# The steps of the recurrence phase: other work in each step, and another order on TensorE

**Trace summary.** How to read it: one execution, slowest core, us unless ns; L and a number is a source line. 1 busy time by engine, 2 the same in 40 slices (tenths; PEclk the granted TensorE clock), 3 DMA queues, 4 the chain that set the end, 5 groups by cost and what they waited for, 6 DMA issues and landing times.

```text
span 1174.9 us, 18839 instructions
## 1 busy us (share of the span) xinstructions
PE 1106.6 (94%) x5557; PEld 592.5 (50%) x5557; DVE 880.4 (75%) x1168; ACT 620.1 (53%) x958; POOL 467.9 (40%) x467
## 2 busy tenths in 40 slices
PE   3889888889899999999999999989999999999998
PEld 1667666667655444444444444434444444444443
DVE  5789888888987657564646555699887888878883
ACT  5698898897886333333333333354544554344530
POOL 2788888798312322332323234602211231113211
PEclk9999999999999999999999999999999999999999
DMA  7334545532168999988898979986777777777752
GB/s 286 114 141 178 214 158 199 205 141 83 73 170 231 299 297 326 285 269 276 243 295 235 301 238 283 244 313 247 257 250 255 286 262 243 247 271 285 243 193 107
DMA packets 196388, 271.55 MB, mean 231 GB/s; under 512 B 83024, under 2 KB 148608, under 8 KB 194560
## 3 DMA queue, kind: packets, MB, share of 16 engines
q1 hardware_dynamic: 196352, 271.12, 70.0%
HBM read 151.54 MB, written 100.66 MB: 215 GB/s over the span
## 4 chain that ended last, share of the span: by engine, by line
PE 70%; issue 7%; DVE 7%; POOL 7%; ACT 5%; DMA 2%; SPq 1%; ACTq 0%; DVEq 0%; POOLq 0%
PE psum L1780 28%; PE psum L1811 26%; PE psum L1724 4%; PE psum L1824 4%; POOL arena L636 2%; DVE arena L1094 2%; PE psum L1632 2%; DVE bns L1147 2%; PE psum L1628 1%; POOL arena L652 1%; PE psum L1655 1%; PE psum L1659 1%; DMA arena<-arena 1%; POOL arena L624 1%; ACT arena L816 1%
## 5 line engine op out<-in xcount | busy, mean ns | idle before, releaser
L1780 PE MATMUL psum<-arena 128*128 128x512 bf16 x1776 | 383.6, 379 | 0.0
L1811 PE MATMUL psum<-arena 128*128 128x512 f16 x1520 | 331.2, 379 | 1.9 <-ACT arena L1059 1.5
L1780 PEld LDWEIGHTS psum<-arena 128*128 128x128 bf16 x1776 | 173.8, 98 | 209.3
L1021 ACT ACTIVATE arena<-psum,cols,sc 128x1024 f32<-128x1024 f32 x111 | 133.7, 1204 | 253.5 <-PE psum L1780 248.7
L1811 PEld LDWEIGHTS psum<-arena 128*128 128x128 f16 x1520 | 148.5, 98 | 181.9 <-ACT arena L1059 2.4
L1390 DVE TENSOR_REDUCE hmax<-arena 128x1024 f32 (+1 forms) x111 | 134.4, 1218 | 130.3 <-ACT arena L1021 129.9
L759 POOL TENSOR_TENSOR arena<-arena 128x1024 f32<-128x1024 f32 x32 | 85.9, 2697 | 287.2 <-DMA arena<-x_spill 279.9
L1042 ACT ACTIVATE arena<-arena,one 128x1024 f32<-128x1024 f32 x125 | 152.5, 1237 | 82.2 <-DMA arena<-h_spill 79.6
L1094 DVE TENSOR_TENSOR_SCAN arena<-dec,psum 128x511 f32<-128x511 f32 x126 | 145.4, 1199 | 0.0
L1472 DVE TENSOR_SCALAR arena<-arena 128x1024 f16<-128x1024 f32 x128 | 113.1, 887 | 40.0 <-ACT arena L1042 39.9
L1632 PE MATMUL psum<-identf,arena 128*128 128x128 f32 x512 | 73.4, 288 | 36.5 <-POOL arena L636 19.1
(11 more groups left out here) (172 smaller groups left out, 1342.7 us busy)
## 6 DMA issues: line engine op xcount, KB each, us to landing
arena<-h_spill SPq DMA_DIRECT2D x128, 512.0 KB, 4.6
h_spill<-arena SPq DMA_DIRECT2D x112, 512.0 KB, 4.3
arena<-in_L_ffn_w_dram SPq DMA_DIRECT2D x36, 512.0 KB, 4.9
arena<-in_ctx_dram SPq DMA_DIRECT2D x16, 1024.0 KB, 11.8
x_spill<-arena SPq DMA_DIRECT2D x8, 2048.0 KB, 6.6
arena<-x_spill SPq DMA_DIRECT2D x32, 512.0 KB, 5.3
out_dram<-arena SPq DMA_DIRECT2D x30, 512.0 KB, 2.7
arena<-in_x_dram SPq DMA_DIRECT2D x7, 2048.0 KB, 8.0
```

What stands on the lines that cost most here:

```text
L1021: nc.scalar.activation(HST[slot].rearrange("p (a s) -> p a s", a=2), psum[:, 2 * (slot % 2):2 * (slot % 2) + 2, :], ACT.Gelu, scale=sc1[:, ...
L1780: last = nc.tensor.matmul(bank(2 * (slot % 2) + h), W1S[jj][:, c, :], xqT(2 * tg_ + h)[:, c, :], start=(c == 0), stop=(c == NC - 1))
L1811: last = nc.tensor.matmul(bank(k), lhs[:, i, :], rhs[:, i, :], start=(i == 0 and not onto), stop=(i == KH - 1), skip_group_check=onto)
```

**Timings so far.**

| what | value |
|---|---|
| median time | 1176.4 us |
| the profiled execution | 1176.73 us, span 1174.9 us, granted clock 0.99 |
| busy over the span | PE 94%, DVE 75%, ACT 53%, POOL 40% |
| VectorE scans, line 1094 | 126, mean 1199 ns |
| ScalarE scaling the numerator's term, line 863, 30 to 300 us | 29, mean 699 ns |
| ScalarE waiting for the denominator's product (line 846 for 1628), 30 to 300 us | 31.2 us |
| GpSimd waiting for the reciprocal (line 652 for 849), 30 to 300 us | 30.6 us |

**Reference program.**

```python
def wkv(time_decay, time_first, k, v):      # k = layernorm(x), v = ctx; (8, 512, 1024)
    w = -jnp.exp(time_decay); u = time_first
    def step(carry, kv_t):
        aa, bb, pp = carry
        kt, vt = kv_t
        ww = u + kt
        q = jnp.maximum(pp, ww)
        e1 = jnp.exp(pp - q); e2 = jnp.exp(ww - q)
        y_t = (e1 * aa + e2 * vt) / (e1 * bb + e2)
        ww2 = pp + w
        q2 = jnp.maximum(ww2, kt)
        e1b = jnp.exp(ww2 - q2); e2b = jnp.exp(kt - q2)
        return (e1b * aa + e2b * vt, e1b * bb + e2b, q2), y_t
    ...   # scan over the 512 positions

x = x + tanh(g_xattn[0]) * wkv(time_decay, time_first, layernorm(x), ctx)
x = x + tanh(g_ffn[0]) * ffn(layernorm(x), w1, b1, w2, b2)   # int8-quantised, 1024 -> 4096 -> 1024, gelu
```

**Modification.** The steps whose numerator's term goes by ScalarE and GpSimd are 2, 4, 6, 7 in place of 0, 2, 5, 7. The maximum of tile 0 moves from step 4 to 5. GpSimd's second pair of products exp(k)v for the next batch goes ahead of the diagonal matrix of step 6 in place of behind it. ScalarE's sums, squares and reciprocal root for the next batch move from steps 0, 1, 2 to 1, 2, 3. VectorE takes the statistics of one tile in each of steps 0, 1, 2 in place of one in 0 and two in 1. On TensorE, den_add of a step goes ahead of the transposes for the next step. The instructions themselves and their number per batch stay.

```diff
--- before.py
+++ after.py
@@ -273,7 +273,7 @@
 
         RAMP_GELU = G0 * NTB
         LAST = NB - 1
-        BY_POOL = (0, 2, 5, 7)
+        BY_POOL = (2, 4, 6, 7)
 
         HT = T // 2
 
@@ -302,7 +302,7 @@
 
         X2_PER = 16
         X2_SQUARE = {3: (0,), 4: (1,), 6: (2, 3)}
-        X2_MAX = {4: (0,), 6: (1,), 7: (2, 3)}
+        X2_MAX = {5: (0,), 6: (1,), 7: (2, 3)}
         AHEAD = 2
         WARM_X = 46
 
@@ -659,6 +659,8 @@
 
                 def batch(b, gen, gen_next, par, first, last):
                     for s in range(NC):
+                        if s == 6 and not last:
+                            ekv(b + 1, gen_next, 1 - par, 0, (2, 3))
                         if not (last and s >= NC - 2):
                             diag(NC * b + s + 1, (s + 1) % NC)
                         if by_pool(s, last):
@@ -669,8 +671,8 @@
                             x2_mean(b - 1)
                         if s == 3 and not last:
                             x_coefs(b + 1, 1 - par)
-                        if s in (5, 6) and not last:
-                            ekv(b + 1, gen_next, 1 - par, 0, (2 * s - 10, 2 * s - 9))
+                        if s == 5 and not last:
+                            ekv(b + 1, gen_next, 1 - par, 0, (0, 1))
                         if last and s == NC - 1:
                             divide_halves()
                         else:
@@ -863,17 +865,20 @@
                     nc.scalar.activation(TERM[:, term_at(s), :], bank(2 * (s % 2)), ACT.Identity, scale=eu[:, s:s + 1]
                                          ).then_inc(num_act, 1)
 
-                def within(b, par, s, first, last):
+                def within(b, gen_next, par, s, first, last):
 
                     def other():
                         if s == 0:
                             exp_k(b, par, 1, (2,))
                         elif s == 1 and not last:
+                            x_sums(b + 1, gen_next, 1 - par, ACT_TILES)
+                        elif s == 2 and not last:
                             x_squares(b + 1, 1 - par, ACT_TILES)
-                        elif s == 2 and not last:
-                            x_rsqrt(b + 1, 1 - par)
-                        elif s == 3 and not first:
-                            x2_mean(b - 1)
+                        elif s == 3:
+                            if not first:
+                                x2_mean(b - 1)
+                            if not last:
+                                x_rsqrt(b + 1, 1 - par)
                         elif s in (4, 5) and not last:
                             exp_k(b + 1, 1 - par, 0, (2 * s - 8,))
                         elif s == 6 and not first:
@@ -894,11 +899,9 @@
                             y_out(b, 2)
                             reciprocal_halves()
                         else:
-                            reciprocal(NC * b + s, s, within(b, par, s, first, last))
+                            reciprocal(NC * b + s, s, within(b, gen_next, par, s, first, last))
                         if s == 0:
                             exp_k(b, par, 1, (3,))
-                        if s == 0 and not last:
-                            x_sums(b + 1, gen_next, 1 - par, ACT_TILES)
                         if s in (4, 5) and not last:
                             exp_k(b + 1, 1 - par, 0, (2 * s - 7,))
                         if s == 7 and not last:
@@ -1190,10 +1193,9 @@
                             scan_halves()
                         else:
                             scan(b, n, s)
-                        if s < 2 and not last:
-                            for t in DVE_TILES[s:s + 1 + s]:
-                                last_bn = x_bn(b + 1, gen_next, 1 - par, t)
-                            if s:
+                        if s in DVE_TILES and not last:
+                            last_bn = x_bn(b + 1, gen_next, 1 - par, s)
+                            if s == DVE_TILES[-1]:
                                 x_moments(last_bn, 1 - par, DVE_TILES)
                         if last and 1 <= s <= G0:
                             prep_w1a(s - 1)
@@ -1662,12 +1664,12 @@
 
                 def batch(b, par, first, last):
                     for s in range(NC):
+                        if not (last and s == NC - 1):
+                            den_add(NC * b + s, s)
                         if s < NC - 1:
                             kv_transpose(b, par, s + 1)
                         elif not last:
                             kv_transpose(b + 1, 1 - par, 0)
-                        if not (last and s == NC - 1):
-                            den_add(NC * b + s, s)
                         if s > 1:
                             y_product(b, NC * b + s - 2, s - 2)
                         elif not first:
```

**Estimate beforehand.** Engine loops and VectorE's longer steps were taken to bound each batch: 33.1 us of loops, about 34.6 with VectorE, up to 35.6 with ScalarE, against 34.8; over 7 boundaries -1.4 to +5.6 us, forecast +0.6, so 1177.0 us (1168.0 to 1185.0).

**After the run.** The edit hardly moved the run time (+0.26%).

The changed kernel took 1179.09 us (median of 10 runs, 1177.05 to 1183.22) against 1176.32 us before (median of 10, 1174.47 to 1178.33): a ratio of 1.0026, 95% interval 1.0015 to 1.0038. The profiled execution took 1178.62 us, with a span of 1176.8 us.

What follows compares the result with a forecast made beforehand.

Steps and rivals of the forecast that it cites:

- Each step becomes one loop over the engines: Recurrence phase: transposes for step s+1 stand behind den_add of s, which waits for the scan of s; loops of 3.4 to 4.35 us.
- The loop lengths: Steps of a batch: four loops of 4.35 us, three of 4.1 and one of 3.4 make 33.1 us.
- VectorE's longer steps: Steps 0, 1 and 7, about 4.4, 4.4 and 4.9 us, exceed their loops and bring a batch to about 34.6 us.
- up to 1 us for ScalarE ahead of step 7: Between steps 6 and 7 ScalarE has some 5 us of work ahead of the term of 7, adding up to 1 us.
- What the boundary gives: Batch boundary: less GpSimd work ahead of it and den_add done inside TensorE's wait save 1.5 to 2 us a batch.
- The batch time of before: Recurrence phase of the kernel before: 34.8 us from one batch's first transposes to the next's.
- 7 like boundaries: Batch change counted over 7 boundaries: -1.4 to +5.6 us in all, upper end discounted, forecast +0.6 us.
- The total: Whole kernel: 1177.0 us, range 1168.0 to 1185.0; slower by over 0.2% 0.38, within 0.2% 0.26.
- The way to the other side: If VectorE, about 31.5 us of work a batch, ends last: batch 33.3 us, kernel about 1166 us; faster by over 0.2% 0.36.

**Why the prediction was right in its time, and what it left out.**

**The main cause.** The change consists of two halves that pull against each other. The evened steps alone (everything in the diff but the order on TensorE) made the kernel faster by 13 us (1163.56 against 1176.77 us); den_add ahead of the transposes costs 15.5 us on top of them (1179.09 against 1163.56), and 11 us by itself (1187.78 against 1176.77). Which of the moved items gives the 13 us was not tested one by one. The difference of the halves is 2.3 us; measured directly, against the kernel before timed beside it (1176.32 us), it was 2.8. What the order does is close a ring of waits. In the changed kernel TensorE's den_add waited 38.1 us for VectorE's scans (4.0 before), ScalarE's scaled term 39.6 us for the transposes behind den_add (11.5 before), and VectorE 25.6 us for that term. The starts of VectorE's steps show where the order costs: with the evened steps a middle batch takes 33.41 us with the transposes first and 34.96 with den_add first, 9.3 us over six; the first batch 31.69 and 37.01 us, 5.3; the last 31.33 and 32.69 to its step 7, 1.4; and the first scan starts 0.4 us later. That is 16.4 of the 16.7 us between the starts of the last step 7 (283.35 and 300.01); the rest is the first of the middle batches, at 35.18.

**Each step becomes one loop over the engines: right.** The forecast for the new order was that the transposes for step s+1 would stand behind den_add of s and so behind its scan. den_add waited 38.1 us for the scans, 30 times, and VectorE idled 1.31 and 0.98 us ahead of steps 4 and 5, where it has least work; with the other order it idled at neither, and waited 1.95 us in place of 1.00 one step later. The loop lengths were put at 4.35 us with the identity products, 4.1 with the scaled term and 3.4 without. Of the steps without much work on VectorE, step 3 (identity products on TensorE meanwhile) measured 4.46 us and step 4 (neither) 3.37. Step 5, at 5.31 us, is longer than any loop that was named: there VectorE has the maximum of tile 0, and its next scan waits 1.00 us for the scaled term of step 6. The Trainium skill, "TensorE: Matmul & The Clock Gate", section "Architectural detail: the array is 16× 32×32, not 1× 128×128", says that TensorE's queue can pull weight loads ahead of running products, while ScalarE and VectorE take their instructions strictly in turn, and GpSimd does so on each of its cores. The trace agrees: neither the transposes behind a waiting den_add on TensorE nor the addition behind a rounding on GpSimd was taken early.

**VectorE's longer steps: right.** They were put at about 4.4, 4.4 and 4.9 us and measured 4.28, 4.27 and 4.67. With up to 1 us for ScalarE ahead of step 7 (step 6 took 4.62 us, 0.5 over its loop) the forecast was 34.6 to 35.6 us for a middle batch; it measured 34.96. The sum is right; the single steps are less even than the loops suggest, 3.98, 4.46, 3.37, 5.31 and 4.62 us for steps 2 to 6.

**What the boundary gives: right in size, wrong in its source.** It was put at 1.5 to 2 us a batch, and credited in part to doing den_add inside TensorE's wait for GpSimd. The evened steps alone brought the middle batches from a mean of 35.09 to 33.41, 1.7 us, and TensorE's wait for GpSimd's products from 19.1 to 9.6 us, 1.4 us a boundary; that the one comes of the other was not tested. Against the four batches of before without slow products they gave 1.3 us. The order by itself did cut the wait for GpSimd from 19.1 to 6.4 us, but the batches grew to a mean of 36.32 (35.20 and 35.45 where no product was slow). It gave nothing.

**The batch time of before: 0.3 us too low, for a reason that was left out.** 34.8 us was read off one batch. Two of the six middle batches took 35.91 and 35.73, and the mean is 35.09. These two have products at the lower clock behind TensorE's wait for GpSimd (the transposes at 124.39 took 1.86 us in place of 1.10, those at 264.28 took 1.81); the forecast had no term for the clock. What was forecast as 0.2 us less to 0.8 us more a batch was 0.1 us less against all six, and 0.24 us more against the four without slow products. The timed runs point the same way: of 23 executions of the kernel before, the ten with a granted clock of 0.987 or 0.988 over the whole span took 1177.08 to 1178.73 us, the four with 0.993 or 0.994 took 1172.80 to 1173.42; the changed kernel had 0.994 to 1.000. So the changed kernel probably won back part of what its longer loops cost by having fewer slow stretches; no run isolates this.

**The ends of the phase: left out.** The forecast counted 7 like boundaries and looked at neither the first nor the last batch. By the profiled executions the whole loss lies there, and the middle is 0.55 us shorter. In the last batch GpSimd also rounds weights, and the scans of step 7 reuse the buffer of the scaled terms, so they wait for GpSimd's last addition. Before, that was the addition of step 5; with steps 2, 4, 6 and 7 it is that of step 6, behind a rounding of 1.12 and 1.04 us. VectorE idled 3.25 us. With that rounding moved behind GpSimd's work for step 6 the idle time fell to 0.93 us and the kernel took 1177.04 us, 2.05 less. This wait belongs to the evened steps: it stood with 3.09 us in the kernel that had only them. The first batch lost 2.48 us and had started 1.65 us sooner, since step 0 no longer waits for a scaled term. Its step 3 alone took 6.72 us (3.31 with the old order), with VectorE waiting 3.59 us for TensorE, whose identity products there took 3.12 us. With the old order in that batch alone it took 31.70 us and the kernel 1174.43.

**The total.** Forecast were 1177.0 us with 1168 to 1185; measured were 1179.09, 2.8 us above before where 0.6 was forecast. That gain and loss nearly cancel in a middle batch was argued correctly; the halves, 13 us and 15.5 us over the kernel, were both far larger than their difference. That the total came so near is in part luck: the 0.6 us were argued from the middle batches, which did not give the loss, and the two ends and the clock, which moved the total by more, weren't in the sum. The way to the other side that was named, faster at 33.3 us a batch and about 1166 us if VectorE is what ends last, has the numbers of what happens when the order is left as it was: 33.41 us and 1163.56 us. Its reason holds only in part. VectorE was busy for 30.0 us a batch there, not 31.5, and still waited 1.95 and 1.12 us a batch for ScalarE's scaled terms of steps 6 and 7.

**After the phase.** The changed kernel's profile made good 1.8 us between step 7 of the last batch and the end. This stretch took 878.6 and 878.8 us in the two kernels with the old steps and 876.4 to 876.8 in the four with the evened ones. In both of the former the granted clock was 0.97 from 750 to 800 us, where TensorE had waited 2.36 and 3.30 us for VectorE; in the four others it was 1.00. A share of 0.97 in 50 us is 3 us at the lower level, 1.5 us lost by estimate, most of the 1.8. Still open is why the wait there is longer with the old steps (0.75 us in the changed kernel), and how much of the first batch's 5.3 us is the clock.

**What to carry to other kernels.**

On an engine that takes its work in order, an instruction that waits for another engine's result of this step should stand behind the work that the other engine needs for its next step; the other way round, the two engines take turns. When a change has two halves, read what each does to the step that the slowest engine takes: here 13 us of gain lay hidden under 15.5 us of loss. A mean over turns of a loop can hide two kinds of turns: list them, and look at the clock where one is longer. And when an item is moved from one step to another, look at the first and the last turn of the loop by themselves, since they carry extra work that the steady turns don't have.

**What the runs showed that was not expected.**

The first batch is more sensitive to the order than any other: 5.3 us against 1.55 us for a middle one. With den_add first, den_add took 2.05 us at 21.76 us, 1.10 us at 26.98 and 31.25, after waits of 1.47 and 2.31 us for scans, and then the transposes took 1.53 and the identity products 3.12 us, before both settled at 1.04 and 1.89. These products took 1.5 to 1.9 times as long as later ones, less than the factor of 2 between the clock's two levels, 1.2 and 2.4 GHz, as would be if only part of each ran at the lower one. The granted clock was 0.83 from 30 to 40 us but 1.00 from 20 to 30 us, so for the first of them the record doesn't show it. With the evened steps and the transposes first, it was 1.00 in each window of 10 us from 20 to 50 us, and den_add took 1.10 us throughout. The kernel before, with its uneven steps, had such slow products too (den_add 2.04 us at 26.88 and at 32.81, clock 0.83 from 20 to 40 us). In the kernel with the rounding moved, whose first batch has the same instructions as the changed one's, more of them were slow, and the batch took 38.57 us in place of 37.01. In the changed kernel's middle batches den_add stayed at 1.13 us at most. In the kernel before, products were slow at four of the seven boundaries (at 90, 124, 230 and 264 us) and not at the others, though TensorE had waited 2.5 to 2.8 us at each of the seven. Which batches are hit varies with the same instructions.
